# Three groups of 128x128 transposes moved from TensorE to block transfers and one VectorE instruction each, and batch 1's output tiles directly behind its values

## The chip, the cores and the metric

The kernel runs on one core of one Trainium2 chip. The metric is the device time of one execution in microseconds, all inputs in HBM at the start and the result in HBM at the end. The time before is 201.76 us, the median of three runs (201.73 to 201.90). TensorE's granted clock was 1.000 of its 2.4 GHz throughout in the profiled execution.

## The reference

The input x is 2 batches of 512 rows of 256 numbers, in 32 bit. Three residual layers follow each other:

```
x = x + 0.5 * ffn(layernorm(x))
x = x + attn(layernorm(x))          # attn(y) itself returns y + out
x = x + 0.5 * ffn(layernorm(x))

ffn(y):  hidden = silu(y W1') * (y W3')          # 1024 wide
         return fwht(hidden) W2'                 # Walsh-Hadamard transform, then down to 256
attn(y): h = layernorm(y) * gamma + beta
         q, k, linear, pre = split(h expand')    # 32, 32, 512, 512
         g = linear * gelu(pre)                  # first half local, second half value
         P = softmax(q k' / sqrt(32) + position term, causal)
         return y + concat(g_local, P value) project'
```

## The kernel before

Everything is kept in two 32-bit "fp32r" parts, a high and a low one, whose products (high by high, high by low, low by high) are summed in PSUM. So after most steps ScalarE writes the high part (a copy), and VectorE the low part (source minus high). The Walsh-Hadamard transform is folded into W2.

Each batch of 512 rows is four row tiles of 128. TensorE contracts over partitions, so a normalized row tile must be turned before it can be multiplied. A step named ("t", n, b, i) does this for normalization n (0: first feed-forward, 1: attention, 2: second feed-forward), batch b and row tile i: two 128x128 transposes by TensorE into a PSUM bank (L1040), then the high part by ScalarE (L620) and the low part by VectorE (L843), into `normed_T`. A step ("pt", 0, b, i) does the same for the softmax probabilities of row tile i: i + 1 transposes (L1158), high (L653) and low (L935), into `probs_T`. The source of the probabilities is `raw`, where the exponentials (L595) stand; that of the normalizations is `normed` (L746).

The other steps: "up" is one of eight hidden chunks of a feed-forward (twelve 128x512 matmuls into two of the four banks of `ring`, then the activation L569, the product L809, the high part L576 and the low part L815); "down" is a row tile of its output; "qk" the queries and keys; "loc" and "val" the gated chunks of the attention layer; "score" a row tile of logits; "vw" value by projection for a row tile; "out" a row tile of the attention's output, whose two sums (L886, L892) VectorE adds into `residual`, followed there by the statistics of the next normalization (L761, L763). After the fourth tile come the variances (L772), the reciprocal roots on POOL (L457) and the four normalizations on VectorE (L746).

The order of the work is written out by hand: `steps()` (L70 to L107) gives one list, and TensorE, ScalarE and VectorE each walk through it in this order, each doing its part of each step. Waits are on semaphores. The steps of TensorE that are not gated chunks share the four banks of `acc` in the order of the list: `occupants()` (L156) makes each wait until the step four places before it has released its bank. A chunk "up" waits for all four low parts of its normalization (L1096). VectorE puts off the low part of a gated chunk into the next step when `deferred()` (L119) allows it.

SP issues nearly all DMAs in program order from one queue: the loads, four copies of q and k halves between partitions (L429), and the eight output tiles (L434).

## Time and profile before

| | |
|---|---|
| Time, median of three runs | 201.76 us |
| The profiled execution's own time | 201.78 us |
| Its span, first to last instruction | 200.0 us |
| Busy: TensorE, VectorE, ScalarE, POOL | 193.4, 132.8, 96.1, 51.5 us |
| Mean granted TensorE clock | 1.000 |
| Transposes by TensorE in the changed groups | 26 of 1033 matmul instructions |
| DMA | 7.72 MB in 4830 packets |

The span is what the rows below are counted in: a start of 97.77 is 97.77 us after the first instruction. The profiled execution took 1.78 us more than its span, which lies outside of the rows. The share of busy time of an engine is an average over stages with different limits; where TensorE waits, the row of its next instruction names how long and for whom.

### The profile page before, as it was taken

What the parts mean: (1) busy time and instruction counts of PE and PEld (TensorE: products, weight loads), DVE (VectorE), ACT (ScalarE), POOL (GpSimd) and SP (SyncE); (2) the same over time, 40 slices, a digit from 0 to 9 for tenths busy, and PEclk for the clock granted to TensorE, in tenths of its full rate; (3) what the DMA queues carried; (4) which work ended last, traced back from release to release, by engine and by line L of the source; (5) the groups of instructions that cost most, each with busy time, mean ns of one, the idle gap of its engine ahead of it and who ended that gap; (6) DMA issues with size and microseconds to landing.
All of it is one profiled execution on the core that took longest, in us unless ns stands there. A gap on an engine that the chain in (4) does not pass through costs nothing.

```text
span 200.0 us, 2981 instructions
## 1 busy us (share of the span) xinstructions
PE 193.4 (97%) x1033; PEld 163.4 (82%) x1033; DVE 132.8 (66%) x306; ACT 96.1 (48%) x189; POOL 51.5 (26%) x58
## 2 busy tenths in 40 slices
PE   7799999999999999999999979999999999999994
PEld 2698887888888888888998858998888888888894
DVE  3748777997879977688699677593773532355522
ACT  2458463869318762687755666312563201433200
POOL 4259795000469900499000200002000000000000
DMA  5990000062000020000200000000000011000011
GB/s 149 343 337 27 0 0 2 0 243 102 0 0 0 3 52 0 2 2 3 52 0 3 0 2 0 3 0 2 0 0 3 0 52 52 0 3 0 0 52 52
DMA packets 4830, 7.72 MB, mean 39 GB/s; under 512 B 848, under 2 KB 3280, under 8 KB 4560
## 3 DMA queue, kind: packets, MB, share of 16 engines
q1 hardware_dynamic: 4368, 7.15, 10.6%
q10 hardware_dynamic: 448, 0.39, 0.7%
q8 instruction: 8, 0.13, 0.3%
q14 instruction: 6, 0.05, 0.1%
HBM read 5.97 MB, written 1.05 MB: 35 GB/s over the span
## 4 chain that ended last, share of the span: by engine, by line
PE 93%; DVE 3%; DMA 1%; ACT 1%; issue 0%; DVEq 0%; ACTq 0%
PE ring L1000 55%; PE acc L1000 35%; PE acc L1040 2%; DMA residual<-x_in 1%; DVE hidden_T L815 1%; DVE bn L731 1%; PE acc L1158 1%; PE acc L1048 1%; DVE gated L809 0%; ACT hidden_T L576 0%; DVE probs_T L935 0%; DVE mean_var L734 0%; DVE normed_T L839 0%; DVE residual L895 0%; ACT normed_T L618 0%
## 5 line engine op out<-in xcount | busy, mean ns | idle before, releaser
L1000 PE MATMUL ring<-normed_T,w_split 128*128 128x512 f32 (+1 forms) x408 | 90.4, 379 | 0.3 <-DVE normed_T L839 0.3
L1000 PEld LDWEIGHTS ring<-normed_T,w_split 128*128 128x128 f32 x408 | 72.6, 188 | 14.6 <-issue 1.1
L569 ACT ACTIVATE gated<-ring 128x512 f32<-128x512 f32 x40 | 23.8, 597 | 52.3 <-PE ring L1000 50.9
L1000 PE MATMUL acc<-w_split,hidden_T 128*128 128x512 f32 (+1 forms) x247 | 45.4, 334 | 0.0
L809 DVE TENSOR_TENSOR gated<-gated,ring 128x512 f32<-128x512 f32 x34 | 23.3, 686 | 30.5 <-PE ring L1000 30.2
L1000 PEld LDWEIGHTS acc<-w_split,hidden_T 128*128 128x128 f32 x247 | 38.4, 189 | 5.6 <-DVE w_split L929 0.4
L815 DVE TENSOR_TENSOR hidden_T<-gated,hidden_T 128x512 fp32r<-128x512 f32 x32 | 23.2, 726 | 1.8 <-ACT hidden_T L576 1.4
L576 ACT ACTIVATE hidden_T<-gated 128x512 fp32r<-128x512 f32 x32 | 20.1, 628 | 5.9 <-DVE gated L809 5.5
L1000 PE MATMUL ring<-normed_T,expand_split 128*128 128x512 f32 x96 | 22.9, 392 | 0.0
L1000 PEld LDWEIGHTS ring<-normed_T,expand_split 128*128 128x128 f32 x96 | 17.7, 188 | 3.6
L886 DVE TENSOR_TENSOR residual<-residual,acc 128x256 f32<-128x256 f32 x24 | 10.0, 415 | 15.2 <-PE acc L1000 15.1
L457 POOL TENSOR_TENSOR rstd<-var_eps,minus_half 128x4 f32<-128x4 f32 x5 | 5.2, 1050 | 39.3 <-DVE var_eps L772 39.2
L1000 PE MATMUL acc<-proj_split,hidden_T 128*128 128x256 f32 x96 | 14.0, 289 | 0.1
L1000 PEld LDWEIGHTS acc<-proj_split,hidden_T 128*128 128x128 f32 x96 | 12.4, 191 | 0.8 <-DVE normed_T L843 0.3
L473 POOL TENSOR_SCALAR outer_norm<-residual,mean_var,rstd 128x256 f32<-128x256 f32 x8 | 12.1, 1512 | 0.2
L620 ACT ACTIVATE normed_T<-acc 128x256 fp32r<-128x256 f32 x20 | 7.6, 382 | 5.5 <-PE acc L1040 3.4
L595 ACT ACTIVATE raw<-raw,soft_stats 128x128 f32<-128x128 f32 (+3 forms) x8 | 4.5, 559 | 8.6 <-DVE soft_stats L865 8.6
L1000 PE MATMUL acc<-w_prod_split,probs_T 128*128 128x256 f32 x60 | 8.5, 283 | 0.0
L843 DVE TENSOR_TENSOR normed_T<-acc,normed_T 128x256 fp32r<-128x256 f32 x20 | 8.3, 419 | 0.2
L485 POOL TENSOR_TENSOR w_split<-raw,w_split 128x512 fp32r<-128x512 f32 x5 | 6.5, 1295 | 6.9 <-DMA w_raw<-w_in 5.2
L895 DVE TENSOR_TENSOR residual<-residual,acc 128x256 f32<-128x256 f32 x16 | 6.7, 420 | 2.1 <-PE acc L1000 1.6
L1000 PEld LDWEIGHTS acc<-w_prod_split,probs_T 128*128 128x128 f32 x60 | 7.8, 192 | 0.0
(91 smaller groups left out, 192.7 us busy)
## 6 DMA issues: line engine op xcount, KB each, us to landing
raw<-w_in SPq DMA_DIRECT2D x7, 256.0 KB, 3.9
w_raw<-expand_in SPq DMA_DIRECT2D x1, 1152.0 KB, 5.2
w_raw<-w_in SPq DMA_DIRECT2D x1, 1024.0 KB, 7.2
out<-residual SPq DMA_DIRECT2D x8, 128.0 KB, 1.7
residual<-x_in SPq DMA_DIRECT2D x6, 128.0 KB, 6.7
w_raw<-proj_in SPq DMA_DIRECT2D x1, 512.0 KB, 6.1
normed<-normed SPq DMA_DIRECT2D x4, 128.0 KB, 2.2
residual<-x_in ACTq DMA_DIRECT2D x2, 128.0 KB, 2.9
```

Source lines behind the costliest of these rows:

```text
L457: nc.gpsimd.tensor_tensor(rstd[:, c], ve[:, c], minus_half[:], ALU.pow).then_inc(rstd_ready, 1)
L473: nc.gpsimd.tensor_scalar(outer[:, t % 2], X[:, b, t], mv[:, c, 0:1], rstd[:, c:c + 1], ALU.subtract, ALU.mult).then_inc(outer_ready, 1)
L485: nc.gpsimd.tensor_tensor(W13[:, c, 1], w13_raw[:, c % 4], W13[:, c, 0].bitcast(F32), ALU.subtract).then_inc(pool_w13_lo, 1)
L569: nc.scalar.activation(gated[:, n % GATE_BUFS], ring_bank(s), ACT.Silu if s[0] == "up" else ACT.Gelu).then_inc(act_ready, 1)
L576: nc.scalar.activation(gate_dst(s, 0), product_tile(s), ACT.Copy).then_inc(gate_hi, 1)
L620: nc.scalar.activation(XT[:, b, 0, :, i * P:(i + 1) * P], src.rearrange("p (k m) -> p k m", k=KD), ACT.Copy).then_inc(xt_hi, 1)
L809: nc.vector.tensor_tensor(product_tile(s), gated[:, n % GATE_BUFS], ring_bank(s, 1), ALU.mult)\
L815: nc.vector.tensor_tensor(gate_dst(s, 1), product_tile(s), gate_dst(s, 0).bitcast(F32), ALU.subtract)\
L843: nc.vector.tensor_tensor(XT[:, b, 1, :, c], source.rearrange("p (k m) -> p k m", k=KD), XT[:, b, 0, :, c].bitcast(F32), ALU.subtract).the ...
L886: nc.vector.tensor_tensor(X[:, b, t], X[:, b, t], half, ALU.add).then_inc(x_half, 1)
L895: nc.vector.tensor_tensor(X[:, b, t], X[:, b, t], acc_bank(s)[:, 0:D], ALU.add).then_inc(x_done, 1)
L1000: return nc.tensor.matmul(out, stationary, moving, start=start, stop=stop)
```

## The change

Three groups of transposes leave TensorE: the probabilities of batch 0, ("pt", 0, 0, i), and normalization 2 of both batches, ("t", 2, b, i). A group is a set of 128x128 tiles, ten for the probabilities, eight for a normalization. Once the whole group is in its place, SP issues sixteen DMAs, one for each 32x32 block position of the tile; each copies that block of all tiles of the group to the transposed block position in a staging tensor, from 32 partitions to 32 others in pieces of 32 numbers (128 bytes). When all sixteen have landed, one VectorE instruction transposes each 32x32 block in itself and writes the whole group back to where it came from. ScalarE and VectorE then make the high and low parts from there instead of from PSUM. TensorE does nothing in these steps, and they hold no bank of `acc`.

The staging tensor shares its memory with `qk_rows`. The order of the list changes with it: in batch 0 the probabilities are taken later, each directly ahead of the same tile's "vw"; batch 1's output tiles come directly behind its "vw", where an "up" chunk had been in between, and alternate with the steps of normalization 2 of batch 0; normalization 2 of batch 1 is computed after the first "up" chunk instead of the fourth, and taken up behind the sixth. In batch 0 the statistics of two output tiles, and of a third, move behind the logits.

```diff
-        return ([("qk", 0, 0, 0)] + down[:2] + score[0][:2] + down[2:3] + score[0][2:] + down[3:]
-                + loc[0] + t[1] + val[0] + pt[0][:3] + [("qk", 0, 1, 0)] + loc[1][:1] + pt[0][3:] + vw[0]
-                + out[:2] + score[1][:2] + out[2:3] + score[1][2:] + out[3:] + val[1] + pt[1] + t[0][:2] + loc[1][1:]
-                + vw[1][:1] + t[0][2:3] + vw[1][1:2] + t[0][3:] + vw[1][2:])
+                + loc[0] + t + val[0] + [("qk", 0, 1, 0)] + loc[1][:1] + alternate(pt[0], vw[0])
+                + out[:2] + score[1][:2] + out[2:3] + score[1][2:] + out[3:] + val[1] + pt[1] + loc[1][1:] + vw[1])
...
-        return (up[0][:1] + tiles("out", 0, 1) + up[0][1:5] + t[:2] + up[0][5:6] + t[2:] + up[0][6:] + up[1][:1]
+        return (alternate(tiles("out", 0, 1), t[0]) + up[0][:6] + t[1] + up[0][6:] + up[1][:1]
                 + tiles("down", 1, 0) + up[1][1:] + tiles("down", 1, 1))
...
+STATISTICS_AFTER = {("out", 0, 0, 0): (), ("out", 0, 0, 1): (), ("out", 0, 0, 2): (),
+                    ("score", 0, 1, 1): (("out", 0, 0, 0), ("out", 0, 0, 1)), ("score", 0, 1, 3): (("out", 0, 0, 2),)}
...
+SHUFFLED = [("pt", 0, 0), ("t", 2, 0), ("t", 2, 1)]
...
+            def shuffle(group):                                   # on SP
+                n, tiles_in = SHUFFLED.index(group), shuffle_tiles(group)
+                if group[0] == "pt":
+                    sp.wait_ge(exp_ready, SOFT[(*group, NT - 1)] + 1)
+                else:
+                    sp.wait_ge(normed_ready, NORMED[(*group, NT - 1)] + 1)
+                if n:
+                    sp.wait_ge(turned, n)
+                for i in range(BLOCKS):
+                    for j in range(BLOCKS):
+                        r, c = slice(i * BLOCK, (i + 1) * BLOCK), slice(j * BLOCK, (j + 1) * BLOCK)
+                        sp.dma_start(staged[c, 0:tiles_in.shape[1], r], tiles_in[r, :, c])\
+                            .then_inc(blocks_moved[n], 16)
+
             for b in range(B):
+                if b and ("pt", 0, 0) in SHUFFLED:
+                    shuffle(("pt", 0, 0))
                 for which in range(2):                            # the q/k copies
...
+            for b in range(B):
+                if ("t", 2, b) in SHUFFLED:
+                    shuffle(("t", 2, b))
...
+            def turn(group):                                      # on VectorE
+                n, tiles_out = SHUFFLED.index(group), shuffle_tiles(group)
+                dve.wait_ge(blocks_moved[n], 16 * BLOCKS * BLOCKS)
+                nc.vector.transpose(tiles_out.rearrange("p m q -> p (m q)"),
+                                    staged[:, 0:tiles_out.shape[1]].rearrange("p m q -> p (m q)")).then_inc(turned, 1)
...
+                if shuffled(s) and i == 0:
+                    turn(s[:3])
                 if pending and not deferred(s):
...
-                if s == ("up", 1, 0, 3):
+                if s == ("up", 1, 0, 0):
                     ffn_normalize(1, 1)
```

VectorE's instructions behind the first gated chunk of batch 1, before (the first row is that chunk's product, `probs_T` the probability lows, `w_prod_split` the "vw" lows, `residual` the first output tile's sums):

```order
L809 TENSOR_TENSOR gated<-gated,ring 128x512 [waits ring_full,act_ready]
L935 TENSOR_TENSOR probs_T<-acc,probs_T 128x4x128 [waits pt_hi]
L815 TENSOR_TENSOR hidden_T<-gated,hidden_T 128x512 [waits gate_hi]
L939 TENSOR_TENSOR w_prod_split<-acc,w_prod_split 128x256 [waits vw_hi] x2
L852 SCALAR_TENSOR_TENSOR qk_rows<-qk_rows,const,normed 128x512 [waits qk_hi,const_in]
L852 SCALAR_TENSOR_TENSOR qk_rows<-qk_rows,const,normed 128x512 [waits qk_hi]
L939 TENSOR_TENSOR w_prod_split<-acc,w_prod_split 128x256 [waits vw_hi] x2
L886 TENSOR_TENSOR residual<-residual,acc 128x256 [waits outer_added,acc_full]
```

And the same place after the change:

```order
L863 TENSOR_TENSOR gated<-gated,ring 128x512 [waits ring_full,act_ready]
L962 STREAM_TRANSPOSE raw<-staged_blocks 128x1280 [waits blocks_moved0]
L998 TENSOR_TENSOR probs_T<-raw,probs_T 128x128 [waits pt_hi]
L869 TENSOR_TENSOR hidden_T<-gated,hidden_T 128x512 [waits gate_hi]
L1002 TENSOR_TENSOR w_prod_split<-acc,w_prod_split 128x256 [waits vw_hi]
L998 TENSOR_TENSOR probs_T<-raw,probs_T 128x2x128 [waits pt_hi]
L1002 TENSOR_TENSOR w_prod_split<-acc,w_prod_split 128x256 [waits vw_hi]
L906 SCALAR_TENSOR_TENSOR qk_rows<-qk_rows,const,normed 128x512 [waits qk_hi,const_in]
L906 SCALAR_TENSOR_TENSOR qk_rows<-qk_rows,const,normed 128x512 [waits qk_hi]
L998 TENSOR_TENSOR probs_T<-raw,probs_T 128x3x128 [waits pt_hi]
L1002 TENSOR_TENSOR w_prod_split<-acc,w_prod_split 128x256 [waits vw_hi]
L998 TENSOR_TENSOR probs_T<-raw,probs_T 128x4x128 [waits pt_hi]
```

The block transpose stands ahead of all four probability lows, three of which had been done before the gated product; it waits for the first group's transfers.

VectorE at batch 1's output tiles after the change (`bn` are the statistics, `normed_T` the lows of normalization 2 of batch 0, the last rows the first "up" chunk); before, the same sums and statistics follow each other with nothing in between, and the lows stand ahead of them:

```order
L940 TENSOR_TENSOR residual<-residual,acc 128x256 [waits outer_added,acc_full]
L946 SCALAR_TENSOR_TENSOR residual<-acc,soft_stats,residual 128x256 [waits recip_ready,acc_full,x_half]
L815 BN_STATS bn<-residual 128x6 [waits x_done]
L817 BN_AGGR mean_var<-bn 128x2 [waits bn_done]
L962 STREAM_TRANSPOSE normed<-staged_blocks 128x1024 [waits blocks_moved1]
L897 TENSOR_TENSOR normed_T<-normed,normed_T 128x2x128 [waits xt_hi]
L940 TENSOR_TENSOR residual<-residual,acc 128x256 [waits outer_added,acc_full]
L946 SCALAR_TENSOR_TENSOR residual<-acc,soft_stats,residual 128x256 [waits recip_ready,acc_full,x_half]
L815 BN_STATS bn<-residual 128x6 [waits x_done]
L817 BN_AGGR mean_var<-bn 128x2 [waits bn_done]
L897 TENSOR_TENSOR normed_T<-normed,normed_T 128x2x128 [waits xt_hi]
```

The second group's transpose waits for its transfers behind the first output tile, and each low stands behind the sums of an output tile.

TensorE at batch 1's "vw" steps (`proj_split`, six matmuls each), before, from the third row tile's transposes of normalization 2 (L1040) to the first "up" chunk (`ring`):

```order
L1040 MATMUL acc<-const,normed 128x128 [waits normed_ready,pt_lo]
L1040 MATMUL acc<-const,normed 128x128
L1000 MATMUL acc<-proj_split,hidden_T 128x256 [waits att_split,xt_lo]
L1000 MATMUL acc<-proj_split,hidden_T 128x256 x5
L1040 MATMUL acc<-const,normed 128x128 [waits normed_ready,xt_lo]
L1040 MATMUL acc<-const,normed 128x128
L1000 MATMUL acc<-proj_split,hidden_T 128x256 [waits att_split,vw_lo]
L1000 MATMUL acc<-proj_split,hidden_T 128x256 x5
L1000 MATMUL acc<-proj_split,hidden_T 128x256 [waits att_split,xt_lo]
L1000 MATMUL acc<-proj_split,hidden_T 128x256 x5
L1000 MATMUL ring<-normed_T,w_split 128x512 [waits xt_lo,w13_lo,gate_ready]
L1000 MATMUL ring<-normed_T,w_split 128x512 x11
```

And after the change, from the first "vw" step to the first output tile:

```order
L1063 MATMUL acc<-proj_split,hidden_T 128x256 [waits gate_lo,att_split,pt_lo]
L1063 MATMUL acc<-proj_split,hidden_T 128x256 x2
L1063 MATMUL acc<-proj_split,hidden_T 128x256 [waits gate_lo]
L1063 MATMUL acc<-proj_split,hidden_T 128x256 x2
L1063 MATMUL acc<-proj_split,hidden_T 128x256 [waits att_split,pt_lo]
L1063 MATMUL acc<-proj_split,hidden_T 128x256 x5
L1063 MATMUL acc<-proj_split,hidden_T 128x256 [waits att_split,pt_lo]
L1063 MATMUL acc<-proj_split,hidden_T 128x256 x5
L1063 MATMUL acc<-proj_split,hidden_T 128x256 [waits att_split,pt_lo]
L1063 MATMUL acc<-proj_split,hidden_T 128x256 x5
L1063 MATMUL acc<-proj_split,hidden_T 128x256 [waits gate_lo,vw_lo]
L1063 MATMUL acc<-proj_split,hidden_T 128x256 x5
```

The transposes and the "up" chunk are gone from between the values and the output tiles; the "up" chunks all follow behind the output tiles.

## Rows read from the trace of the kernel before

**Rows 1.** The page, busy time (us, share of the span, instructions).

```profile
span 200.0 us, 2981 instructions
...
PE 193.4 (97%) x1033; PEld 163.4 (82%) x1033; DVE 132.8 (66%) x306; ACT 96.1 (48%) x189; POOL 51.5 (26%) x58
```

**Rows 2.** Chain that ended last, 92 to 145 us (start, us, what).

```profile
92.89 0.66 PE acc L1158 x6
...
97.67 0.44 PE acc L1158 x4
98.11 7.76 PE acc L1000 x63
...
108.76 5.49 PE ring L1000 x24
...
123.84 2.75 PE ring L1000 x12
126.59 6.47 PE acc L1000 x54
133.06 10.91 PE ring L1000 x48
143.97 0.44 PE acc L1040 x4
```

**Rows 3.** Timeline of TensorE, 116 to 117 (start, us, instruction, [idle before]).

```profile
115.95 0.44 PE L1040 MATMUL acc<-const,normed 128*128 128x128 f32 x2 [0.62 <-DVE probs_T L935]
116.89 0.44 PE L1040 MATMUL acc<-const,normed 128*128 128x128 f32 x2 [0.50 <-DVE probs_T L935]
```

**Rows 4.** Timeline of VectorE, 97 to 118.

```profile
97.77 0.69 DVE L809 TENSOR_TENSOR gated<-gated,ring 128x512 f32<-128x512 f32 x1 [1.55 <-PE ring L1000]
...
100.65 1.40 DVE L852 SCALAR_TENSOR_TENSOR qk_rows<-qk_rows,const,normed 128x512 fp32r<-128x512 f32 x2
101.97 0.75 DVE L939 TENSOR_TENSOR w_prod_split<-acc,w_prod_split 128x256 fp32r<-128x256 f32 x2
102.63 0.41 DVE L886 TENSOR_TENSOR residual<-residual,acc 128x256 f32<-128x256 f32 x1
...
103.59 0.43 DVE L761 BATCH_NORM_STATS2 bn<-residual 128x6 f32<-128x256 f32 x1
...
104.16 0.40 DVE L886 TENSOR_TENSOR residual<-residual,acc 128x256 f32<-128x256 f32 x1
...
108.80 0.42 DVE L886 TENSOR_TENSOR residual<-residual,acc 128x256 f32<-128x256 f32 x1
...
111.77 1.38 DVE L746 TENSOR_SCALAR normed<-residual,mean_var,rstd 128x256 f32<-128x256 f32 x4 [1.14 <-POOL rstd L457]
113.07 0.68 DVE L809 TENSOR_TENSOR gated<-gated,ring 128x512 f32<-128x512 f32 x1
...
116.41 1.48 DVE L935 TENSOR_TENSOR probs_T<-acc,probs_T 128x256 fp32r<-128x256 f32 x3
```

**Rows 5.** Busy time of each engine in a stretch (columns as in its first line).

```profile
core 0: us, PE busy (x) PEld busy (x) DVE busy (x) ACT busy (x) POOL busy (x), PEclk, DMA share, GB/s
98.80:110.40 11.60, 11.46 (x85) 10.66 (x84) 11.18 (x32) 7.06 (x17) 0.00 (x0) 1.00 0.01 1
```

**Rows 6.** Timeline of ScalarE, last exponential of batch 0.

```profile
80.59 0.72 ACT L595 ACTIVATE raw<-raw,soft_stats 128x512 f32<-128x512 f32 x1
```

**Rows 7.** SP's lines of the q/k copies and the w13 loads (ns min/median/max).

```profile
L429 SPq DMA_DIRECT2D normed<-normed x4: 462/492/517, 70.1 to 96.2; - x4
...
DMA to landing us min/median/max: 2.2/2.2/2.2
...
L404 SPq DMA_DIRECT2D raw<-w_in x7: 328/432/587, 2.9 to 13.0; - x7
```

**Rows 8.** Timeline of SP, the first two q/k copies.

```profile
70.10 1.14 SPq L429 DMA_DIRECT2D normed<-normed  x2
```

**Rows 9.** DMA from 12 to 13 us, packets.

```profile
DMA packets 418, 0.36 MB, mean 357 GB/s; under 512 B 170, under 2 KB 293, under 8 KB 418
```

More of the change, by code:

```diff
@@ L92, in attention @@
     def attention():
[L94 removed]
+        down, out, t = tiles("down", 0, 1), tiles("out", 0, 0), tiles("t", 1, 1)
         loc, val, score, pt, vw = ([tiles(kind, 0, b, n) for b in range(B)] for kind, n in
@@ L127, in numbered, with shuffled @@
     return {s: n for n, s in enumerate(s for s in STEPS if s[0] in kinds)}
+SHUFFLED = [("pt", 0, 0), ("t", 2, 0), ("t", 2, 1)]
+BLOCK = 32
+BLOCKS = P // BLOCK
+def shuffled(s):
+    return s[:3] in SHUFFLED
 GATES = numbered({"up", "loc", "val"})
 NORMED = numbered({"t"})
-ACCS = numbered({"t", "qk", "had", "down", "score", "pt", "vw", "out"})
+ACCS = {s: n for n, s in enumerate(s for s in STEPS if s not in GATES and not shuffled(s))}
 SUMS = numbered({"down", "out"})
@@ L227, in build_macaron @@
         HID = sb("hidden_T", [P, HIDDEN_SLOTS, 2, S], F32R)
+        with nc.sbuf_tensor("staged_blocks", [P, sum(range(1, NT + 1)), P], F32) as staged:
+            pass
         QKS = sb("qk_rows", [P, 2, S], F32R)
+        sb("staged_rest", [P, sum(range(1, NT + 1)) * P - 2 * S])
         gated = sb("gated", [P, GATE_BUFS, S])
@@ L280, in build_macaron @@
         warm_done = sem("warm_done")
+        blocks_moved = [sem(f"blocks_moved{n}") for n in range(len(SHUFFLED))]
+        turned = sem("turned")
         pos_abs, pos_exp, pos_ln, pos_slope = sem("pos_abs"), sem("pos_exp"), sem("pos_ln"), sem("pos_slope")
@@ L325, in affine_out, with shuffle_tiles, transposed_probs @@
             return acc_bank(s)[:, D:2 * D]
+        def shuffle_tiles(group):
+            if group[0] == "pt":
+                return raw[:, 0:sum(range(1, NT + 1)) * P].rearrange("p (m q) -> p m q", q=P)
+            return normed[:, :, :].rearrange("p t (k q) -> p (t k) q", q=P)
+        def transposed_probs(s):
+            source = logits(*s[2:]) if shuffled(s) else acc_bank(s)[:, 0:(s[3] + 1) * P]
+            return source.rearrange("p (j q) -> p j q", q=P)
         def filled(s):
+            if shuffled(s):
+                return turned, SHUFFLED.index(s[:3]) + 1
             return (ring_full, ring_end(s)) if s in RING else (acc_full, ACCS[s] + 1)
@@ L615, in transposed_high @@
                     act.wait_ge(*filled(s))
-                    src = acc_bank(s)[:, 0:D]
+                    src = normed[:, i] if shuffled(s) else acc_bank(s)[:, 0:D]
                 if s[:3] == ("t", 0, 0):
@@ L753, in normed_free @@
                     before = next(r for r in NORMED if NORMED[r] == n - NT)
-                    dve.wait_ge(*filled(("t", 0, 0, s[3] | 1) if n < 2 * NT else before))
+                    if shuffled(before):
+                        dve.wait_ge(xt_lo, n - NT + 1)
+                    else:
+                        dve.wait_ge(*filled(("t", 0, 0, s[3] | 1) if n < 2 * NT else before))
             def tile_statistics(kind, s):
@@ L835, in transposed_low @@
                 else:
-                    source = acc_bank(s)[:, 0:D]
+                    source = normed[:, i] if shuffled(s) else acc_bank(s)[:, 0:D]
                 dve.wait_ge(xt_hi, n + 1)
@@ L972, in _ @@
                     tile_statistics("attention", s)
-                if kind == "out":
-                    tile_statistics("ffn1", s)
+                for m in STATISTICS_AFTER.get(s, (s,) if kind == "out" else ()):
+                    tile_statistics("ffn1", m)
                 if s == ("down", 0, 0, NT - 1):
```

10 lines of the change are left out of this document (6 added, 4 removed).

## The prediction

> **What bounds the kernel now.** I read the page first. TensorE is busy for 193.4 of the 200.0 us, VectorE for 132.8 [rows 1], so anything taken from TensorE's queue may count. The profiled execution took 201.78 us, 1.78 more than its span, and the median is 201.76: I add everything to 201.78. Next the chain of waits in order of time: it is TensorE nearly throughout, and it gives the price of each transpose group and of the work around it [rows 2]. A 128x256 matmul costs 0.12 us (54 in 6.47), an "up" or "loc" chunk of twelve 128x512 about 2.73, a transpose 0.11 (4 in 0.44 or, with no pause, 6 in 0.66). TensorE's own timeline shows that two of the transposes were also waited for, 0.62 and 0.50 us [rows 3]. Last the timeline of VectorE, since the change gives it work and makes it wait: it is busy for 11.18 of the 11.60 us from 98.8 to 110.4, as TensorE is for 11.46, and first pauses for POOL, ahead of 111.77 [rows 4, 5]. So batch 0's output stage is bound by both engines, not by TensorE alone.
>
> **What is removed.** Ten probability transposes, 0.66 + 0.44; eight of normalization 0, 0.88 by the price above; eight of normalization 1, 0.44 and 0.44 again; and the two idle stretches, 1.12 [rows 2, 3]. If nothing else moved, this would be 4.0 us.
>
> **VectorE, batch 0.** The turn is one instruction of 1280 elements per partition. No row shows a transpose on VectorE. Its 512-element operations take 0.68 and its 256-element ones 0.41 [rows 4], so 1.05 ns an element: a pitch of 1.41 for the turn of 1280 elements and 1.14 for one of 1024. Below it is bounded by nothing (a turn that costs only its overhead, 0.06), above by twice the rate, 2.8 and 2.2, as nothing here shows 32-bit data going through a different path. I take the nearest rows, 1.41 and 1.14. The Trainium skill, "VectorE: DVE Perf Modes", section "The three transpose paths", has 311 ns for a 128x128 bf16 tile on VectorE; ten tiles would by that be an estimated 3.1 us, which would add some 3 us to my sum over both stages. No row here can decide it.
>
> Now the order. The last score's exponential ends at 81.3 [rows 6]. Qk and the "loc" chunk of batch 1 fill 93.55 to 97.67 today, 4.12 us; with the three transposes ahead of them gone they end at 92.89 + 4.12 = 97.01. VectorE then does: gate from 97.12, 0.60; turn, 1.41, to 99.13; then it waits for ScalarE's copy and does the first probability low (0.17) to 99.74; waits for ScalarE's gate copy (0.63, behind that) and does the gate low, 100.12 to 100.72. Then four vw lows at 0.33, the two qk lows at 0.66 and the probability lows of 256, 384 and 512 (1.37 together, the x3 row) make 4.06: the first output product starts at 104.8. Today it starts at 102.63 [rows 4]. The three removed transposes had let 0.9 us of these lows be done while VectorE was otherwise idle, before 97.77. From here to the normalization the same instructions follow without a pause (only the statistics change places), so the end of the four normalizations slides as well, from 113.07 to 115.23.
>
> TensorE feels it through the PSUM banks: output tile 2 needs the bank of tile 0, free when its two sums are in, 0.96 after 104.8 (102.63 to 103.59 today). So tile 2 runs 105.8 to 107.6 (15 matmuls), two scores 0.37 (an estimate from their 896 columns, 512 being about 0.22), tile 3 from 107.97 to 110.13 (18 matmuls). Its bank needs the second logits; four logits cost 104.16 to 108.80 less two tiles of 1.53, so 1.6 together, and the first two are done by 107.3. Today tile 3 ends at 108.76 [rows 2]. **Batch 0: +1.37 where 1.10 was removed.**
>
> **TensorE, up to batch 1's output.** "val" 5.49 to 115.62, four probability transposes 1.10, "loc" 2.73, vw 24 x 0.12 = 2.88, to 122.33; output tiles 6.47, to 128.80. The banks are free in time, since the probability lows end at about 119.4. There is no "up" chunk left in between to cover anything.
>
> **VectorE, batch 1.** Output tile 0 is complete at 123.41, and its sums and statistics (1.53) end at 125.05. Behind them now stands the turn, with three output tiles and all four normalized lows behind it. It waits for 16 transfers. SP issues a q/k copy in 0.49 (median), two in 1.14, a w13 load in 0.33 to 0.59, and a copy lands 2.2 after its start [rows 7, 8]. I take 0.57 each, half of the two copies' 1.14, which are the only SBUF to SBUF ones. The last starts 15 x 0.57 = 8.55 after 115.23 and lands at 125.98. The bounds: 0.33, landing at 122.4 and not waited for; and an issue that grows with the pieces. A w13 load of 128 rows takes 0.43 (median); 256 would take 0.86 and 320 would take 1.07.
>
> SP's queue is passed too: batch 1's two q/k copies now stand behind the first group's sixteen issues, which are through at 81.3 + 9.1 = 90.4; today's last copy starts at 96.2, so they are not late.
>
> Moving the data I take as shorter than issuing it. In one microsecond of full engines 418 packets moved, 170 of them under 512 bytes [rows 9], 38 ns of one engine each. A group's 5120 pieces at this price are 320 per engine, 12.2 us, at most (9.8 for 4096); the small ones must be cheaper than this mean, as 0.36 MB went with them. The Trainium skill, "DMA: Bandwidth & Descriptors", section "Specifications", wants 512 bytes or more, as less is read, modified and written; the row has 170 such packets in a microsecond that still moved 357 GB/s, so by the trace that rule costs little here, and with it the transfers would be nearer to the 12.2.
>
> From 125.98: turn 1.14; ScalarE's copy and its hand-over 0.46; low 0.34; three times sums and statistics 1.53 and a low 0.34, that is 5.61; the variances 0.2, between the last two; visible 0.1: 133.85. Only then may "up" begin, since each chunk waits for the fourth low. TensorE, done at 128.80, is idle for 5.05 us. Even a VectorE without a backlog would leave 1.53 + 0.2 + 0.34 + 0.1 = 2.2 us, because tile 3's sums stand ahead of the fourth low.
>
> Today "up" tile 0 starts at 123.84, and the output tiles end at 133.06; without its 2.75 the same point is 130.31. **So +3.54 at this point**, all of the above included. After it eight transposes go, 0.88 [rows 2]. The third group has cover: normalized at 138.7, landed 10.75 later at 149.4, and its turn stands behind the sixth chunk, at 133.85 + 16.4 = 150.2. Its lows are done near 154.3; "up" of batch 1 wants them at 155.7. **Sum: 3.54 - 0.88 = +2.66, 204.4 us.**
>
> **Rivals.**
> 1. The transfers are late (212.2). The instructions issue in proportion to their pieces, or the pieces cost TensorE's cover in some other way. Probabilities: 81.3 + 16.1 + 2.2 = 99.6 instead of 97.7, +1.9. Normalization 0: 15.1 instead of 10.75, +4.35. Normalization 1: 153.8, 1.55 past its slack. Sum 7.8 over the forecast. For it: a group has 4096 or 5120 pieces, and before no DMA had over 128 rows. Against: issue times of 64-row and 128-row DMAs don't rise (0.49 and 0.43).
> 2. The turn is slow (206.9): at twice the time per element, +1.4 in batch 0 and +1.1 in batch 1. This is the skill's figure as a mechanism. For it: nothing in the rows. Against: nothing either.
> 3. The other side, faster (200.9). The point of decision is the fourth normalized low against the end of the output tiles. If the turn costs its overhead alone, batch 0 loses nothing against today, normalization ends at 113.8, and with issues of 0.33 the blocks are there at 121.0; the lows then follow 123.65 by 6.6, at 130.3: no loss there, and 0.88 gained. With the issues at 0.57 this turn would give 202.1. So a gain wants both ends at once. That all 4.0 us come back is excluded by the 2.2 us above and the busy VectorE.
> 4. No change, when one of the two is in between.
>
> **Chances.** The forecast 0.55 (its own range 203.0 to 206.0), late transfers 0.20, slow turn 0.09: slower 0.84. Faster 0.10, no change 0.06, "no change" being within 0.2%, about what a measurement of this kernel tells apart. The range goes from 202.2 (nearly a free turn) to 212.5 (the late transfers).
>
> **What the profile of the changed kernel would show.** TensorE idle for 5 us ahead of the first "up" of batch 0, released by VectorE's normalized low; VectorE's first output product of batch 0 two microseconds later than today; the turns at 1.5 and 1.2 us; the SP queue with issues of 0.5 to 0.6; DVE waiting under 1 us for the second group's blocks and not for the first and third. The forecast is wrong if the issue or landing of a group exceeds 11 us, or if TensorE's stall before "up" is under 3 us.

## The result: 208.28 us, slower by 3.2%

| | before | after |
|---|---|---|
| Median of 4 runs each, same chip | 201.75 us | 208.28 us (207.74 to 208.61) |
| Ratio, 95% interval | | 1.0319 [1.0302, 1.0337] |
| Profiled execution, span | 201.78, 200.0 us | 208.37, 206.6 us |
| Mean granted TensorE clock | 1.000 | 0.983 |

The forecast was +2.7 us, and it is +6.5. The direction and the place were right; the size was not.

The page of the kernel after, busy time, where [rows 1] has it before:

```profile
span 206.6 us, 2970 instructions
...
PE 193.1 (93%) x1007; PEld 162.0 (78%) x1007; DVE 136.3 (66%) x309; ACT 95.5 (46%) x189; POOL 51.6 (25%) x58
```

TensorE lost 26 instructions, some 2.9 us at 0.11 each, and is busy for as long as before (193.1 against 193.4). So besides the 6.9 us that it is idle longer (13.5 against 6.6), something must have made its remaining instructions longer. TensorE's waits name the first part (engine, line, released by, us in total, times, longest):

```profile
PE ring L1063 <- DVE normed_T L897: 5.8, 1, 5.8
PE acc L1063 <- DVE w_prod_split L1002: 1.9, 2, 1.3
PE ring L1063 <- DVE gated L863: 0.5, 1, 0.5
PE acc L1063 <- DVE residual L946: 0.5, 1, 0.5
```

Before, TensorE's only waits in this stretch were the 1.12 us of [rows 3]. Now there are 8.7, the largest ahead of the first "up" chunk of batch 0. The chain that ended last shows what that chunk waited for, in order of time, from the normalizations of batch 0 on:

```profile
114.03 1.06 DVE normed L797 x3
115.12 0.64 SPq L468
...
124.31 0.61 SPq L468
124.96 1.93 DMA staged_blocks<-normed
126.91 1.26 DVE normed L962
...
129.04 0.42 DVE residual L940
...
133.69 0.44 DVE bn L815
...
135.01 18.35 PE ring L1063 x72
...
154.74 1.17 DVE normed L962
156.32 0.62 ACT hidden_T L627
...
157.66 1.01 DVE normed_T L897 x3
158.66 0.61 DVE gated L863
159.32 3.03 PE ring L1063 x12
162.35 2.69 PE acc L1063 x15
```

Where [rows 2] shows TensorE from end to end, there is none of it here from 115 to 135. SP issues sixteen transfers one after the other, VectorE turns the blocks, and then it does three output tiles' sums and statistics with a low of the normalization between each: the 129.04 to 133.69 rows are not needed by the "up" chunk at all, they only stand ahead of its fourth low.

TensorE's timeline over the same stretch (start, us, instruction, [idle before <- released by]), where [rows 2] has the chunks at 2.73 each:

```profile
101.36 0.98 PE L1063 MATMUL acc<-proj_split,hidden_T 128*128 128x256 f32 x6 [1.33 <-DVE w_prod_split L1002]
...
110.38 5.63 PE L1063 MATMUL ring<-normed_T,expand_split 128*128 128x512 f32 x24
...
127.61 1.60 PE L1063 MATMUL acc<-w_prod_split,probs_T 128*128 128x256 f32 x12
135.01 23.78 PE L1063 MATMUL ring<-normed_T,w_split 128*128 128x512 f32 x96 [5.80 <-DVE normed_T L897]
159.32 3.03 PE L1063 MATMUL ring<-normed_T,w_split 128*128 128x512 f32 x12 [0.53 <-DVE gated L863]
```

Eight chunks take 23.78 us; at [rows 2]'s 2.73 they would take 21.8. The windows of 2 us say why (busy us of PE, PEld, DVE, ACT, POOL, then TensorE's granted clock, the DMA share, GB/s):

```profile
131.00:133.00 2.00, 0.00 (x0) 0.00 (x0) 1.90 (x6) 0.00 (x0) 0.00 (x0) 0.72 0.00 0
133.00:135.00 2.00, 0.00 (x0) 0.02 (x1) 1.72 (x6) 0.00 (x0) 0.38 (x1) 0.50 0.00 0
135.00:137.00 2.00, 1.99 (x5) 1.63 (x6) 0.00 (x0) 0.00 (x0) 0.73 (x1) 0.50 0.00 0
137.00:139.00 2.00, 2.00 (x7) 1.59 (x6) 0.00 (x0) 0.60 (x1) 0.00 (x0) 0.57 0.03 8
139.00:141.00 2.00, 2.00 (x11) 1.61 (x10) 1.17 (x3) 0.00 (x0) 0.00 (x0) 1.00 0.00 0
```

While TensorE is idle its granted clock falls from 1.00 to 0.50, that is to 1.2 GHz, and it is still there when the matmuls resume: the windows from 135 to 139 hold all or part of 5 and of 7 matmuls, the next one of 11.

**The account of the span.** The first "up" chunk starts at 135.01, against 130.31 as the prediction counts it for before: +4.70. The nine chunks from there to 162.35 take 27.34 us, where nine of 2.73 would be 24.57: +2.77, of which 0.53 is the wait at 159.32 and most of the rest the clock (run 1). The third group's transposes are gone: -0.88. Together +6.6, which is 206.6 - 200.0.

### The profile page after: what moved, and what is told of

The parts are those of the page before. It is cut to its first block, busy times and chain, and to the rows that moved or that the text cites. A ratio compares the mean times of both kernels' runs of the same rounds, so it can differ in the third digit from the quotient of the medians.

```text
span 206.6 us, 2970 instructions
## 1 busy us (share of the span) xinstructions
PE 193.1 (93%) x1007; PEld 162.0 (78%) x1007; DVE 136.3 (66%) x309; ACT 95.5 (46%) x189; POOL 51.6 (25%) x58
## 3 DMA queue, kind: packets, MB, share of 16 engines
HBM read 5.97 MB, written 1.05 MB: 34 GB/s over the span
## 4 chain that ended last, share of the span: by engine, by line
PE 73%; DVE 15%; SPq 4%; issue 2%; DMA 2%; ACT 1%; POOL 1%; DVEq 0%; ACTq 0%
PE ring L1063 48%; PE acc L1063 23%; SPq L468 4%; DVE residual L946 1%; DVE bn L815 1%; PE acc L1103 1%; DMA residual<-x_in 1%; DVE residual L940 1%; DVE normed L962 1%; DVE gated L863 1%; DVE hidden_T L869 1%; DMA staged_blocks<-normed 1%; DVE raw L919 1%; DVE normed_T L897 1%; DVE raw L962 1%
## 5 line engine op out<-in xcount | busy, mean ns | idle before, releaser
L1063 PE MATMUL ring<-normed_T,w_split 128*128 128x512 f32 (+1 forms) x408 | 91.9, 384 | 6.6 <-DVE normed_T L897 5.8
L1063 PEld LDWEIGHTS ring<-normed_T,w_split 128*128 128x128 f32 x408 | 73.9, 192 | 22.3 <-issue 6.7
L1063 PE MATMUL acc<-proj_split,hidden_T 128*128 128x256 f32 x96 | 13.1, 285 | 1.8 <-DVE w_prod_split L1002 1.3
L528 POOL TENSOR_TENSOR residual<-residual,outer_norm 128x256 f32<-128x256 f32 x8 | 7.3, 918 | 0.7
L863 DVE TENSOR_TENSOR acc<-gated,ring 128x512 f32<-128x512 f32 x6 | 4.1, 691 | 4.7 <-ACT gated L620 2.5
```

What stands on the lines that cost most here:

```text
L528: nc.gpsimd.tensor_tensor(X[:, b, t], X[:, b, t], outer[:, t % 2], ALU.add).then_inc(outer_added, 1)
L863: nc.vector.tensor_tensor(product_tile(s), gated[:, n % GATE_BUFS], ring_bank(s, 1), ALU.mult)\
L1063: return nc.tensor.matmul(out, stationary, moving, start=start, stop=stop)
```

## The experiments

Theory: the order of the lows behind the output tiles, and the transfers, make the idle time; the clock falls in it and is paid for afterwards; batch 0's group has its own price. Rivals, one per run: the transfers themselves slow TensorE, the group on VectorE is at fault however it is ordered, the chunks are long for another reason. Line numbers of these kernels can differ from those above by some 20.

### 1. Keep TensorE busy in the idle time (e1_warm)

```diff
+                    if s == ("up", 1, 0, 0):
+                        for m in range(NT):
+                            if m:
+                                pe.wait_ge(xt_lo, NORMED[("t", 2, 0, m - 1)] + 1)
+                            for _ in range(7 if m < 3 else 5):
+                                mm(ring_bank(s), warm[:, 0:P], warm[:], True, True)
                     pe.wait_ge(xt_lo, NORMED[("t", 2 * f, b, NT - 1)] + 1)
```

> The changed kernel with 26 matmuls of zeros (128x512, into the ring banks that the next chunk overwrites) put where TensorE waits for normalization 2 of batch 0: seven behind the output tiles and seven, seven and five behind the first, second and third low part. Nothing else is different, the wait for the fourth low stays. Theory: the changed kernel loses some 2 us because TensorE's granted clock falls to 0.50 after the 5.8 us of idle time and stays there until 138 us. With the engine kept at work the clock stays at 1.00 and the time is 206.3 us (205.9 to 206.7), first up chunk still at 135.0. Rival: the first chunks are slow for another reason (the gated products behind VectorE's backlog) and the time stays at 208.2.

Measured: 206.60 us (206.14 to 206.72), 1.0231 [1.0214, 1.0248]. TensorE's timeline:

```profile
129.01 5.79 PE L1063 MATMUL ring<-warm 128*128 128x512 bf16 x26
134.91 22.08 PE L1063 MATMUL ring<-normed_T,w_split 128*128 128x512 f32 x96
```

The time is inside of the expected range. The chunk begins as late as without the edit (134.91 against 135.01), the granted clock is 1.00 in all windows from 127 to 141, and the eight chunks take 22.08 instead of 23.78. **The clock is worth 1.7 us of the 6.5**, by the median as by the rows.

### 2. The lows together, ahead of the other output tiles (e5_lows_first)

```diff
-        return (alternate(tiles("out", 0, 1), t[0]) + up[0][:6] + t[1] + up[0][6:] + up[1][:1]
+        out = tiles("out", 0, 1)
+        return (out[:1] + t[0] + out[1:] + up[0][:6] + t[1] + up[0][6:] + up[1][:1]
```

> The changed kernel with one thing of its list moved: the four steps of normalization 2 of batch 0 stand together behind the first output tile instead of one behind each. Theory: the four lows are ready at about 130.1, 4.9 us sooner, since they no longer stand behind the sums of three output tiles; TensorE idles about 1 us and its clock doesn't fall; the third group's normalization comes only 4 us earlier than now while its place in the list comes 5 to 7 us earlier, which costs up to 1.5 us in a wait. Time 202.2 us (201.3 to 203.2). Rival: VectorE is simply full here and what is put last costs instead (gates of the up chunks): no better than 206.

Measured: 202.67 us (202.34 to 203.24), 1.0050 [1.0032, 1.0067], granted clock 1.000. TensorE's timeline:

```profile
129.98 22.02 PE L1064 MATMUL ring<-normed_T,w_split 128*128 128x512 f32 x96 [1.06 <-DVE normed_T L898]
153.61 3.02 PE L1064 MATMUL ring<-normed_T,w_split 128*128 128x512 f32 x12 [1.61 <-DVE gated L864]
```

The time is inside of the expected range. No instruction is added or taken away, and the places of three steps in a list give back 5.6 of the 6.5 us by the medians. By the rows it is 5.3: 4.74 of idle time and 1.7 of clock, less 1.1 because the wait behind the third group, now earlier wanted than its blocks have landed, grows from 0.53 to 1.61. The turn still waits 1.43 us for the transfers; the 1.06 ahead of "up" is that.

### 3. The second group back on TensorE, everything else as after (e2_norm0_pe)

```diff
-SHUFFLED = [("pt", 0, 0), ("t", 2, 0), ("t", 2, 1)]
+SHUFFLED = [("pt", 0, 0), ("t", 2, 1)]
```

> The changed kernel with the second group (normalization 2 of batch 0) transposed by TensorE again, in the same places of the list; the first and third groups stay block transfers. Theory: the block transfers' landing (1.4 us of wait), the turn (1.2) and the hand-over behind it are gone from VectorE's queue, 0.9 us of transposes come back; the last low is ready about 2 us behind the last output tile, TensorE idles about 2 us, too short for its clock to fall: first up chunk near 132.0, time 203.3 us (202.7 to 204.2). Rival: the missing up chunk between the values and the output tiles is what costs, not the transfers; then at least 206.

Measured: 204.07 us (203.75 to 205.69), 1.0127 [1.0086, 1.0168]. Three of the four executions, at a mean clock of 1.000, took 203.75 to 204.26, close to the expectation; the profiled one took 205.69, and it shows

```profile
132.25 8.00 PE L1063 MATMUL ring<-normed_T,w_split 128*128 128x512 f32 x27 [2.12 <-DVE normed_T L897]
```

with a granted clock of 0.66 from 133 to 135 and 0.50 from 135 to 137: 27 matmuls in 8.00 us. The expectation that an idle time of about 2 us costs no clock failed in one execution of four. What it says of the group itself held: with the same alternating order and TensorE's own transposes TensorE still stands for 2.12 us ahead of "up". So 2.12 us are there in this order without any block transfer, and the other 3.7 of the 5.80 came with the transfers, the turn and the copies behind them. This divides the idle time in another way than run 2, where the lows' place alone takes 4.74 away with the transfers still there: the two causes meet in the same microseconds. The rival, that the missing "up" chunk costs at least 206, fell.

### 4. Half of the second group's transfers issued by POOL (e3_two_queues)

```diff
-                for i in range(BLOCKS):
+                for i in range(BLOCKS if group not in HALVED else BLOCKS // 2):   # on SP
...
+            def other_half(group):                                                # on POOL
+                pool.wait_ge(normed_ready, NORMED[(*group, NT - 1)] + 1)
...
+                for i in range(BLOCKS // 2, BLOCKS):
+                    for j in range(BLOCKS):
+                        nc.gpsimd.dma_start(staged[c, 0:tiles_in.shape[1], r], tiles_in[r, :, c])\
+                            .then_inc(pool_moved[n], 16)
...                                  # HALVED = [("t", 2, 0)]; VectorE waits for both halves
```

> The changed kernel with eight of the second group's sixteen block transfers issued by GpSimd instead of SP, at the same time as SP's eight. Theory: the last transfer lands some 4 us earlier, before VectorE has finished the first output tile's sums, so its wait of 1.4 us goes; the rest of its queue (turn, sums, lows) stays, the first up chunk starts near 133.6 and the clock still falls: 206.8 us (206.3 to 207.3). Rival: the late transfers are the main cost of this place; then 204 or less.

Measured: 206.97 us (206.22 to 207.18), 1.0248 [1.0227, 1.0269], inside of the expected range. The turn starts at 125.22 without a wait, and TensorE is idle for 4.25 instead of 5.80 us. As many bytes and pieces move as in after, so the time was the issuing queue's and not the DMA engines'. The wait for the transfers is worth 1.3 us. Nor do the transfers slow TensorE: in after, the thirty 128x256 matmuls from 119.69 to 123.28, with the second group moving all the while, take 0.12 us each, as in [rows 2].

### 5. Batch 0's probabilities back on TensorE (e4_probs_pe)

```diff
-                + loc[0] + t + val[0] + [("qk", 0, 1, 0)] + loc[1][:1] + alternate(pt[0], vw[0])
+                + loc[0] + t + val[0] + pt[0][:3] + [("qk", 0, 1, 0)] + loc[1][:1] + pt[0][3:] + vw[0]
...
-STATISTICS_AFTER = {("out", 0, 0, 0): (), ...}
+STATISTICS_AFTER = {}
...
-SHUFFLED = [("pt", 0, 0), ("t", 2, 0), ("t", 2, 1)]
+SHUFFLED = [("t", 2, 0), ("t", 2, 1)]
```

> The changed kernel with the first group (probabilities of batch 0) back on TensorE, in the order and with the statistics of the kernel before; the other two groups stay. Theory: VectorE's queue in batch 0 loses the turn and its bubbles, the four normalizations end at 113.1 instead of 115.0, and all behind follows 1.9 us earlier, including the transfers of the second group: 206.4 us (206.0 to 206.9). Rival: the ten transposes saved on TensorE pay for the turn, so that batch 0 is neutral: 208.2.

Measured: 207.18 us (206.79 to 207.60), 1.0274 [1.0260, 1.0289]: 1.1 us less than after by the medians, where 1.9 was expected, and outside of the expected range. In the profiled executions it is 1.6, and "up" starts 1.62 earlier (133.39). The waits for `w_prod_split` and the output sums are gone (only 5.7 and 0.5 are left), while the idle time before "up" stays at 5.71. This run alone gives the sign and not the size; the next one gives the size from the other side.

### 6. Batch 0's probabilities alone, in the kernel before (e10_probs_only)

```diff
-SHUFFLED = [("pt", 0, 0), ("t", 2, 0), ("t", 2, 1)]
+SHUFFLED = [("pt", 0, 0)]
...                                  # second_ffn() and the rest of attention() as in before
```

> The kernel before with only the first group (probabilities of batch 0) as block transfers, in the changed kernel's order of batch 0 and with its statistics behind the logits; all else as before. Theory: the ten transposes, 1.1 us, go from TensorE, and VectorE's queue grows by the turn and its bubbles, which slides normalization and TensorE by 1.6 to 1.9 us: 203.4 us (203.0 to 203.9). Rival: this group is neutral or gains, and only normalization 2 costs: 201.8 or less.

Measured: 203.54 us (203.24 to 203.79), 1.0098 [1.0081, 1.0115]: +1.9 us, granted clock 1.000, inside of the expected range. TensorE's timeline:

```profile
101.04 0.98 PE L1065 MATMUL acc<-proj_split,hidden_T 128*128 128x256 f32 x6 [1.32 <-DVE w_prod_split L1004]
...
104.77 0.38 PE L1065 MATMUL acc<-qk_rows 128*128 128x256 f32 x1 [0.60 <-DVE w_prod_split L1004]
105.61 0.98 PE L1065 MATMUL acc<-proj_split,hidden_T 128*128 128x256 f32 x6 [0.47 <-DVE residual L948]
```

Ten transposes of 1.1 us leave TensorE, and 2.4 us of waits take their place: VectorE, which had next to no idle time here [rows 4, 5], got 1.5 us more to do and the lows later. That is 1.3 us of the 1.9; the profiled execution's span is 1.5 longer, and the rest isn't assigned.

### 7 and 8. Second and third group only, lows first (e6_combined, e6b_combined_sp)

```diff
-SHUFFLED = [("pt", 0, 0), ("t", 2, 0), ("t", 2, 1)]
+SHUFFLED = [("t", 2, 0), ("t", 2, 1)]                   # batch 0 in before's order
+HALVED = [("t", 2, 1)]                                  # e6 only: half of the third group by POOL
...
-        return (alternate(tiles("out", 0, 1), t[0]) + up[0][:6] + t[1] + up[0][6:] + up[1][:1]
+        return (out[:1] + t[0] + out[1:] + up[0][:6] + t[1][:1] + up[0][6:7] + t[1][1:] + up[0][7:] + up[1][:1]
```

> Only normalization 2 is shuffled, in both batches; batch 0's probabilities as in the kernel before; the four lows of batch 0 together behind the first output tile; of the third group half of the transfers issued by GpSimd, and its steps spread, the first behind the sixth up chunk and the other three behind the seventh. Theory: first up chunk at 128.3 instead of 135.0 (and 130.3 for the same point of the kernel before), no stall of TensorE over 1.5 us, clock at 1.00, third group hidden: 199.2 us (198.6 to 200.2), faster than both kernels. Rival: VectorE's backlog behind the lows delays the gated products of the first up chunks, and the gain of this place is given back there: 201 to 202.

> The same kernel as e6_combined, with all sixteen transfers of the third group issued by SP. Theory: they land at about 147.2, VectorE waits for them 1.8 us, and the lows are 1 to 1.5 us late for the first up chunk of batch 1: 200.4 us, 1.2 over e6_combined. Rival: TensorE's four ring banks cover the wait; then the same time as e6_combined.

Measured: e6 201.05 us (200.95 to 201.26), 0.9965 [0.9953, 0.9977], the first version faster than before; e6b 203.72 us (202.23 to 204.05), 1.0076 [1.0048, 1.0104]. Both expectations were too low, by 1.9 and 3.3 us. TensorE's timeline of e6, then of e6b:

```profile
128.26 22.00 PE L1084 MATMUL ring<-normed_T,w_split 128*128 128x512 f32 x96 [1.00 <-DVE normed_T L914]
151.94 3.00 PE L1084 MATMUL ring<-normed_T,w_split 128*128 128x512 f32 x12 [1.68 <-DVE normed_T L914]
```

```profile
128.66 22.02 PE L1063 MATMUL ring<-normed_T,w_split 128*128 128x512 f32 x96 [0.95 <-DVE normed_T L897]
153.35 4.33 PE L1063 MATMUL ring<-normed_T,w_split 128*128 128x512 f32 x12 [2.66 <-DVE normed_T L897]
```

I had spread the third group's steps over two chunks to help VectorE; that put the last two lows (151.04 in e6) behind the product of the eighth chunk, and the ninth chunk waits for the fourth low. The time of e6 is one that its rival named (201 to 202), but not for the rival's reason: the first eight chunks take 22.00 us, no more than in e5 (22.02). In e6b the blocks land later still, the wait is 2.66, and the twelve matmuls behind it take 4.33 instead of 3.00: the clock fell again, to 0.50 in the window from 153 to 155. Its six executions fall into two kinds, two of 202.23 and 202.31 at a mean clock of 1.000, four of 203.60 to 204.05 at 0.990 to 0.992.

### 9. The third group alone, its steps spread in the same way (e7_third_only)

Half of its transfers are POOL's, and batch 1 is normalized behind the second "up" chunk.

```diff
-SHUFFLED = [("pt", 0, 0), ("t", 2, 0), ("t", 2, 1)]
+SHUFFLED = [("t", 2, 1)]                                # the rest in before's order
...
+        return (up[0][:1] + tiles("out", 0, 1) + up[0][1:6] + t[:1] + up[0][6:7] + t[1:] + up[0][7:] + up[1][:1]
```

> The kernel before with only the third group (normalization 2 of batch 1) as block transfers, half of them issued by GpSimd, normalized behind the second up chunk, its steps behind the sixth and seventh. Theory: eight transposes, 0.88 us, go from TensorE, and the group's transfers and turn are hidden by the up chunks: 200.9 us (200.7 to 201.3). Rival: hand-overs and the turn on VectorE cost as much: 201.75.

Measured: 202.83 us (202.61 to 202.97), 1.0050 [1.0038, 1.0062]. Both the theory and the rival missed: 0.88 us of transposes go, and a wait of 1.68 us comes ahead of the ninth chunk (at 153.67), as in e6. Together that is 0.8 of the 1.1 us. VectorE's timeline shows the order that makes it, the last two of the four lows behind the low part of a chunk, which itself waited for ScalarE:

```profile
152.16 0.69 DVE L887 TENSOR_TENSOR hidden_T<-gated,hidden_T 128x512 fp32r<-128x512 f32 x1 [0.36 <-ACT hidden_T L645]
152.77 0.75 DVE L915 TENSOR_TENSOR normed_T<-normed,normed_T 128x256 fp32r<-128x256 f32 x2
```

### 10. The third group alone, one chunk earlier and together (e9_third_early)

Against e7:

```diff
-        return (up[0][:1] + tiles("out", 0, 1) + up[0][1:6] + t[:1] + up[0][6:7] + t[1:] + up[0][7:] + up[1][:1]
+        return (up[0][:1] + tiles("out", 0, 1) + up[0][1:5] + t + up[0][5:] + up[1][:1]
```

> e7_third_only with all four steps of the third group behind the fifth up chunk. In e7 the last two lows stood behind the eighth chunk's gated product and TensorE waited 1.7 us for them; without that wait only the saving of eight transposes is left. Theory: 201.0 us (200.8 to 201.4), just under the kernel before. Rival: the group can't be hidden in this order of the list, because the transfers land only at 145, behind the fifth chunk's product; VectorE's wait then delays the gates by over 1 us: 201.8 or more.

Measured: 201.65 us (201.37 to 201.97, 11 runs), 0.9999 [0.9990, 1.0008]: no change. The wait is now 0.53 ahead of the eighth chunk, for a product that stands behind the turn and the lows. The turn waits for nothing (144.98), so the rival's reason fell, but the theory's 201.0 was missed as well. Against e7 it is 1.18 us faster, and the wait is 1.15 shorter: the place of the lows is what e7 paid for. 0.88 less 0.53 would be 0.35 faster than before, which the profiled execution shows (201.37); the interval of the medians, -0.2 to +0.2 us, excludes it, and what takes the difference I leave open.

### 11. Both normalization groups on two queues, the third together (e8_no_waits)

e6 with both groups halved between SP and POOL, and the third group's four steps together behind the fifth chunk:

```diff
-HALVED = [("t", 2, 1)]
+HALVED = [("t", 2, 0), ("t", 2, 1)]
...
-        return (out[:1] + t[0] + out[1:] + up[0][:6] + t[1][:1] + up[0][6:7] + t[1][1:] + up[0][7:] + up[1][:1]
+        return (out[:1] + t[0] + out[1:] + up[0][:5] + t[1] + up[0][5:] + up[1][:1]
```

> e6_combined with two places mended: the second group's transfers are also halved between SP and GpSimd, and all four steps of the third group stand behind the fifth up chunk, so that its lows are done before the gated product that the last ring banks wait for. Theory: the 1.0 us of idle time ahead of the first up chunk of batch 0 goes (the transfers land before the first output tile's sums end), and the 1.7 us ahead of the first up chunk of batch 1 go too, since the third group's transfers have landed by 142.2 and nothing but this group's place held its lows back: 198.4 us (198.0 to 199.2). Rival: TensorE waits there for VectorE's total work and not for the order; then at least half of the 1.7 us comes back in the gated products and the time is 199.8 or more.

Measured: **198.77 us (198.67 to 199.00), 0.9859 [0.9845, 0.9873]**: faster than both kernels, by 2.9 us than before (201.67 on its chip) and by 9.5 than after, and inside of the expected range. TensorE's timeline:

```profile
114.33 1.25 PE L1244 MATMUL acc<-const,raw 128*128 128x128 f32 x10
115.34 3.00 PE L1084 MATMUL ring<-normed_T,expand_split 128*128 128x512 f32 x12
118.17 3.76 PE L1084 MATMUL acc<-proj_split,hidden_T 128*128 128x256 f32 x30
121.76 0.52 PE L1084 MATMUL acc<-w_prod_split,probs_T 128*128 128x256 f32 x3
...
127.52 19.23 PE L1084 MATMUL ring<-normed_T,w_split 128*128 128x512 f32 x84
147.28 5.73 PE L1084 MATMUL ring<-normed_T,w_split 128*128 128x512 f32 x24 [0.53 <-DVE gated L880]
```

The 0.53 us at 147.28 is TensorE's only wait from 60 us to the end that its rows name. It is a third of the 1.68 of e6: the lows are early enough, and a gated product stands behind them, as in after and e9. The turns start at 123.86 and 142.63 and neither waits. The second group's four lows follow in one row at 125.63 and end at 127.06, 0.46 us ahead of the chunk that wants them. The "up" chunk that the change took away from between the values and the output tiles is missing here too, so its absence alone doesn't make TensorE wait.

The gain is larger than the removals that the prediction priced: 0.88 + 1.12 + 0.88 less 0.53 is 2.35. The same stretch of TensorE in before shows the rest:

```profile
114.08 1.25 PE L1158 MATMUL acc<-const,raw 128*128 128x128 f32 x10
...
117.08 3.02 PE L1000 MATMUL ring<-normed_T,expand_split 128*128 128x512 f32 x12
119.94 0.88 PE L1000 MATMUL acc<-proj_split,hidden_T 128*128 128x256 f32 x6
...
123.68 2.91 PE L1000 MATMUL ring<-normed_T,w_split 128*128 128x512 f32 x12
```

From the probability transposes to the "loc" chunk it is 3.00 us in before and 1.01 in e8; the 24 matmuls of "vw" take 3.74 in before and, at e8's 3.59 for 30, 2.87. So the second group's eight transposes cost 2.86 us in before, not 2.00. Of this 1.12 are the two waits, and the other 1.74 make 0.43 for each of the four pairs, twice the 0.22 that the forecast took from four in a row. Why a pair costs this much isn't shown.

## Why the prediction was right in its direction and wrong in its size

**Right.** The order mechanism: the fourth low behind the third output tile's sums, and TensorE's idle time there, are the bulk of the loss (run 2); the idle time was forecast at 5.05 us and is 5.80. The profile of after has the first output product of batch 0 at 104.95 (104.8 forecast), the end of the output tiles at 110.38 (110.13), the end of the normalizations at 115.01 (115.23), batch 1's output tiles through at 129.21 (128.80). Rival 1 fell: sixteen transfers of 320 pieces are issued as fast as those of 256 (615 and 611 ns). Rival 2, the slow turn, is the nearest by its number (206.9) and fell by its mechanism. VectorE's turns and SP's transfers (durations min/median/max in ns, first and last start):

```profile
L468 SPq DMA_DIRECT2D staged_blocks<-normed x32: 586/611/638, 115.1 to 151.6; - x32
L468 SPq DMA_DIRECT2D staged_blocks<-raw x16: 615/615/726, 81.6 to 91.6; - x16
L962 DVE STREAM_TRANSPOSE normed<-staged_blocks x2: 1237/1241/1245, 126.9 to 154.7; 128x1024 f32<-128x1024 f32 x2
L962 DVE STREAM_TRANSPOSE raw<-staged_blocks x1: 1506/1506/1506, 97.9 to 97.9; 128x1280 f32<-128x1280 f32 x1
```

The turns go at the price of the nearest rows: 265 ns for 256 elements more, 1.04 ns an element, where 1.05 was taken, and at 1.5 and 1.2 us as the forecast's last part has them. By the 311 ns per bf16 tile of the Trainium skill, "VectorE: DVE Perf Modes", section "The three transpose paths", the ten tiles were an estimated 3.1 us; one instruction over all ten 32-bit tiles measured 1.51, so the measurement decides against that estimate. One sum of the prediction is off without effect: its terms for the seven lows and two qk lows of batch 0 add up to 4.01, not 4.06.

**Wrong, step 1: the clock has no term.** The prediction forecasts TensorE idle for 5.05 us and then counts the chunks behind it at 2.73 each ("its turn stands behind the sixth chunk, at 133.85 + 16.4"). That is the price at full clock, and the granted clock of before was 1.000, so its trace could not show the other. It was the largest miss: 1.7 us by run 1, 23.78 against 22.08. The Trainium skill, "TensorE: Matmul & The Clock Gate", section "What's actually happening", says that an idle array goes to 1.2 GHz; the windows from 131 to 137 agree, and a forecast of several idle microseconds should have carried it as a term.

**Wrong, step 2: the issues.** "I take 0.57 each, half of the two copies' 1.14." From the first start at 115.12 to the last at 124.96 it is 15 x 0.656: the instruction is 0.61 and there is 0.04 to the next. That is +1.29 over the 8.55, less 0.27 for a landing of 1.93 instead of 2.2 and 0.11 for the earlier first issue: the blocks land 0.91 late. From the first issue to the last landing it is 11.77 us, over the 11 that the prediction itself named as a sign of being wrong. So VectorE waited 1.45 us for them at 126.91, where under 1 us was forecast. The turn, the copies and the hand-overs add 0.25. Together the "+3.54 at this point" is +4.70.

**Wrong, step 3: "The third group has cover".** Its blocks landed in time and its turn did not wait (154.66), but the turn and the four lows stand ahead of a gated product which TensorE needs for a bank of `ring`. The lows were in time for their own reader and late for their neighbour's: 0.53 us. The excess of the span over the forecast's sum, 6.6 - 2.66 = 3.9, is 1.16 of these, 1.7 of clock, 0.53 here, and some 0.5 in the chunks behind 135.01 that I can't assign.

**A term mis-sized without effect.** The removed work was 1.10 + 2.86 + 0.88 = 4.8 us rather than 4.0 (run 11). The forecast summed absolute times of after up to the first chunk, so nothing came of it there, but the limit of what such a change could return was set too low.

**The transfers' data.** The prediction's 9.8 us for a group of 4096 pieces, if each small piece costs a row's mean of 38 ns, was an upper bound, and it was far too high: from 115.6 to 126.9, while the second group moved,

```profile
115.60:126.90 11.30, 11.30 (x85) 10.69 (x84) 8.04 (x19) 5.03 (x12) 0.00 (x0) 1.00 0.29 47
```

the DMA share is 0.29, that is 3.3 us of each engine, or some 13 ns for a piece of 128 bytes. Run 4 confirms that the data was not the limit: a second issuing queue shortens the same transfers. The Trainium skill, "DMA: Bandwidth & Descriptors", section "Why small descriptors are slow (HBM only)", says that transfers inside of SBUF do not pay the penalty of small descriptors. The trace doesn't bear this out in full: 47 GB/s at a share of 0.29 is an estimated 162 GB/s at full share, less than half of the 357 of [rows 9], where most pieces are of 512 bytes or more and come from HBM. Here that cost stayed hidden behind the issues.

**Where the 6.5 us are, by runs.**

| part | us | from |
|---|---|---|
| order of the lows, with the clock that it costs, less a longer wait at the third group | 5.6 | run 2 |
| in it, or beside it: the clock alone | 1.7 | run 1 |
| transfers behind one queue | 1.3 | run 4 |
| batch 0's group | 1.1 to 1.9 | runs 5, 6 |
| third group, in another place of the list and on two queues | 0.0 (-0.2 to +0.2) | run 10 |

The parts overlap (idle time that one of them leaves, another would have filled), so they do not add up to 6.5.

## What to carry to other kernels

When a transpose moves from TensorE to a queue and VectorE, place its steps by two neighbours: ahead of all work on VectorE that its reader does not need, and not ahead of a product that frees a bank; the same two groups of transposes cost 6.5 us with a third in one order and gave 2.9 us back without it in another, with half of the transfers on a second queue. If a forecast has TensorE idle for microseconds, price some matmuls behind the gap at half clock as well: here 5.8 us of idle time cost 1.7 us more behind it. And do not move work to an engine that the trace shows without idle time in that stretch: ten transposes, 1.1 us of TensorE, moved to VectorE there cost 1.9 us.

## What the runs showed of the hardware that I had not expected

- The granted clock fell behind idle times of quite different lengths, and not in every execution of one kernel. Idle time ahead of the chunk in the profiled execution, and executions with a mean clock of 0.992 or less: 5.8 us, 4 of 4 (after); 5.7, 4 of 4 (e4); 4.25, 4 of 4 (e3); 2.66, 4 of 6 (e6b); 2.12, 1 of 4 (e2); 1.68 and less, none (e5, e6, e7, e8, all at 0.998 or more). Within one kernel the difference is 1.3 to 1.9 us (e2, e6b).
- In e2 the clock was still 1.00 when TensorE resumed at 132.25, and 0.66 and 0.50 in the windows from 133 to 137, while it was busy throughout. The fall came behind the idle time and not in it.
- A block copy of 32 partitions costs SP 0.61 us with 8 pieces per partition and with 10, more than the 0.49 of the q/k copies [rows 7]. POOL issues eight in 4.84 us (e8), 0.6 each, so two queues halve the time.
- The block transpose on VectorE takes 1.04 ns per 32-bit element and partition beyond some 0.18 us (1506 ns for 1280, 1241 for 1024), as much per element as its sums and products of two tensors [rows 4].
